# Routed expert places on Trainium2: one load instruction for the two places of a pair, without the assertion on each

## The chip, the cores and the metric

The kernel runs on one core of a Trainium2 chip. The metric is the device time of one execution in microseconds, lower is better; a kernel's time is the median of its runs. The core's engines are named as in the profile: PE is TensorE (PEld its weight loads, PEldq and PEq its instruction sequencer), DVE is VectorE, ACT is ScalarE, POOL is GpSimd, SP is SyncE, which issues DMAs.

## The reference

Two blocks of attention, each followed by the same feed-forward layer, on x of 2 x 1024 tokens of 256 numbers. The feed-forward layer is what matters here: a shared part and a routed part, in which each token goes through 2 of 8 experts.

```python
x = x + attn_a(_layernorm(x), ...)
x = x + _L0_ffn_ref(_layernorm(x), ...)
x = x + attn_b(_layernorm(x), ...)
x = x + _L0_ffn_ref(_layernorm(x), ...)

# in _L0_ffn_ref, x is (tokens, 256)
shared_out = jax.nn.silu(x @ sw1.T) * (x @ sw2.T) @ sw3.T      # 1024 hidden
scores = jax.nn.sigmoid(x @ router_w.T)
_, top_idx = jax.lax.top_k(scores + expert_bias, 2)
...                                                            # the two scores, normalised: combine (T, 8)
h12 = jnp.einsum('td,ehd->teh', flat_x, w12)                   # 2 x 128 hidden an expert
h1, h2 = jnp.split(h12, 2, axis=-1)
out_e = jnp.einsum('teh,edh->ted', jax.nn.silu(h1) * h2, w3)
routed_out = jnp.einsum('ted,te->td', out_e, combine)
return shared_out + routed_out
```

## The kernel before

A layer of the kernel is attention, then the feed-forward layer: a first part of the shared units (chunks of 512 tokens by units of 128 hidden numbers), the routed part, and the rest of the shared units with the sums of all parts. Between the two, only the routed part uses PE. It is the place that the change touches, once in each of the two layers.

The routed part sorts the 2 x 2048 (token, expert) choices by expert into slots and pads each expert's to full tiles of 128 rows. There are at most 40 tiles, worked in SPAIRS = 20 pairs a layer. Which expert a tile belongs to is known only at run time. DVE works it out for all 40 tiles (L1827 to L1833): it counts, takes the minimum with the last expert's number (7), multiplies by WIDTH = 768, the columns of one expert in the weight tiles, and casts the result to 32-bit integers in the tile `offset`, one number a tile of rows. The weights of all experts lie side by side in `wexp_h` and `wexp_l`, the high and low parts of a split in two (each product is three matmuls: high by high, low by high, high by low; helper `split_product`, L237 to L239).

For a pair i of tiles (a = 0, 1) the engines do this, step by step:

- GpSimd gathers the rows by two indirect DMAs (L816) into one of RPAIRS = 4 buffers `rows_in`; it may run ahead until a buffer's transposes are done.
- PE, `turn_rows` (L1201): four transposes, 128x128, into PSUM. ACT casts them to `rx_h` (L1422), DVE subtracts for `rx_l` (L1957).
- PE, `up_rows`: reads the two places of the pair from `offset` into registers of its sequencer (L1212), waits for `rx_l` of the pair (L1213) and for `rh` of the pair two before (L1214, through a helper on L231), and does 12 matmuls whose moving operand starts at a register's place in `wexp_h` and `wexp_l`. ACT takes the silu (`rsg`, L1428), DVE multiplies (`rh`, L1963).
- PE, `turn_hidden` (L1231): two transposes. ACT casts (`rh_h`, L1435), DVE subtracts (`rh_l`, L1970).
- PE, `down_rows`: six matmuls with the same two registers (`at.pop`). ACT copies the result to `rows_out` (L1441), one of three buffers, and issues its DMA to `outs` (L1446).

PE's stream has these four interleaved: step k is turn_rows(k), up_rows(k-1), turn_hidden(k-2), down_rows(k-3). So in PE's stream the loads of L1212 stand behind the down matmuls of the pair three before and the four transposes of the next pair, and ahead of the pair's own up matmuls. ACT's step k is: issue the DMA of rows_out(k-4), rx_h(k), rsg(k-1), rh_h(k-2), rows_out(k-3). DVE's is rx_l(k), rh(k-1), rh_l(k-2). Operands indexed by n % 2 have two buffers, and a wait on the pair two before guards each.

Behind the routed part, GpSimd gathers the outputs back (L826) once the DMAs to `outs` have landed, DVE adds them to x with their scores (L1949), and PE goes on with the shared units (L237 to L239 and L1168).

Of the kernel before, what the change touches and what calls it, by code (L numbers as in the profile page):

```python
# [32 lines left out]
NEXP = 8  # L33
# [24 lines left out]
WIDTH = 3 * E  # L58
# [169 lines left out]
def wait(eng, sem, count):  # L228

    if not isinstance(count, int) or count > 0:  # L230
        eng.wait_ge(sem, count)  # L231

def split_product(pe, out, terms):

    for n, (lh, ll, rh, rl) in enumerate(terms):
        pe.matmul(out, lh, rh, start=n == 0, stop=False)  # L237
        pe.matmul(out, ll, rh, start=False, stop=False)  # L238
        last = pe.matmul(out, lh, rl, start=False, stop=n == len(terms) - 1)  # L239
    return last  # L240

def program(nc, x, w_a, b_a, fc_a, b_fc, w_b, fc_b, w_units, router, ebias, iota, consts, slopes, krows, out):
# [15 lines left out]
    with ExitStack() as ctx:  # L259
        def sb(name, shape, dt):  # L260
            return ctx.enter_context(nc.sbuf_tensor(name, shape, dt))
# [35 lines left out]
        offset = sb("offset", [P, 2 * SPAIRS], U32)  # L297
# [30 lines left out]
        at = base[1] + 24 * kb  # L328
# [537 lines left out]
        def _(pe):  # L866
# [322 lines left out]
            def routed(f):  # L1189
                at = {}  # L1190

                def turn_rows(i):
                    n = SPAIRS * f + i
                    pe.wait_ge(rows_arrived[n % RPAIRS], 32 * (n // RPAIRS + 1))
                    if i < 2:
                        pe.wait_ge(h_done, FS * f + 2 * SHARED)
                    else:
                        pe.wait_ge(rxl_done, n - 1)
                    for a in range(2):
                        for k in range(KE):  # L1200
                            last = pe.transpose(bank[n % 2][:, 2 * P * k + P * a:2 * P * k + P * a + P],  # L1201
                                                rows_in[:, n % RPAIRS, a, P * k:P * k + P], ident)
                    last.then_inc(rtr_done, 1)

                def up_rows(i):
                    n = SPAIRS * f + i
                    if i == 0:
                        pe.wait_ge(exp_split, 2 * POOL_EXPERTS * (f + 1))
                        pe.wait_ge(exp_low_done, (NEXP - POOL_EXPERTS) * (f + 1))
                        pe.wait_ge(owner_done, f + 1)  # L1210
                    for a in range(2):
                        at[2 * i + a] = pe.value_load(offset[0:1, 2 * i + a:2 * i + a + 1], min_val=0, max_val=WIDTH * (NEXP - 1))  # L1212
                    pe.wait_ge(rxl_done, n + 1)  # L1213
                    wait(pe, rh_done, n - 1)  # L1214
                    for a in range(2):
                        ts = slice(P * a, P * a + P)
                        w = at[2 * i + a]
                        last = split_product(pe, bank[2 + n % 2][:, E * a:E * a + E], [
                            (rx_h[:, n % 2, k, ts], rx_l[:, n % 2, k, ts], wexp_h[:, bass.ds(w + E * k, E)], wexp_l[:, bass.ds(w + E * k, E)])
                            for k in range(KE)])  # L1220
                    last.then_inc(rup_done, 1)

                def turn_hidden(i):
                    n = SPAIRS * f + i
                    pe.wait_ge(rh_done, n + 1)
                    if i < 2:
                        pe.wait_ge(shared_added, 2 * NCH * f + 2)
                    else:
                        pe.wait_ge(rhl_done, n - 1)
                    for a in range(2):  # L1230
                        last = pe.transpose(bank[4 + n % 2][:, P * a:P * a + P], rh[:, n % 2, a, :], ident)  # L1231
                    last.then_inc(rht_done, 1)

                def down_rows(i):
                    n = SPAIRS * f + i
                    pe.wait_ge(rhl_done, n + 1)
                    if i < 2:
                        pe.wait_ge(shared_added, 2 * NCH * f + 4)
                    else:
                        pe.wait_ge(ry_done, n - 1)  # L1240
                    for a in range(2):
                        ts = slice(P * a, P * a + P)
                        w = at.pop(2 * i + a)
                        last = split_product(pe, bank[6 + n % 2][:, E * a:E * a + E], [
                            (rh_h[:, n % 2, ts], rh_l[:, n % 2, ts], wexp_h[:, bass.ds(w + 2 * E, E)], wexp_l[:, bass.ds(w + 2 * E, E)])])
                    last.then_inc(rdown_done, 1)

                for k in range(SPAIRS + 3):
                    if k < SPAIRS:
                        turn_rows(k)  # L1250
                    if 0 <= k - 1 < SPAIRS:
                        up_rows(k - 1)
                    if 0 <= k - 2 < SPAIRS:
                        turn_hidden(k - 2)
                    if k >= 3:
                        down_rows(k - 3)
# [836 lines left out]
```

## Time and profile before

| | us |
|---|---|
| median of 3 runs (1109.36 to 1112.65) | 1110.86 |
| the profiled execution | 1109.39 |
| its span, first to last instruction | 1107.6 |

| engine | busy us | share of the span | instructions |
|---|---|---|---|
| PE (matmul) | 1015.4 | 92% | 6850 |
| PEld (weight load, beside PE) | 645.5 | 58% | 6850 |
| DVE | 762.9 | 69% | 1564 |
| ACT | 588.3 | 53% | 1262 |
| POOL | 401.8 | 36% | 426 |

The mean granted clock of TensorE is 0.986 of full speed. The span is that of one execution, and 1.8 us of its time lie around it. Register work, waits and DMA issues of a sequencer are not counted as busy; a view of one source line shows them, with a q behind the engine's name. Matmuls are pipelined, and the recorded durations overlap: the distance between two starts tells more than a duration. "Idle before" is time in which an engine had no recorded work, and the name behind the arrow is what ended it; "issue" means that nothing which the profile shows was waited for.

### The profile page before, as it was taken

How to read it: one execution, taken by the hardware profiler on the slowest of the kernel's cores; microseconds unless marked ns; L12 is line 12 of the kernel's file. 1: busy time of each engine (PE TensorE's matmuls, PEld its weight loads, DVE VectorE, ACT ScalarE, POOL GpSimd, SP SyncE). 2: the span in 40 equal slices, each digit the busy share in tenths (PEclk: the TensorE clock that was granted, in tenths of full speed). 3: DMA queues.
4: the chain of work that ended last, by engine and by line, in shares of the span. 5: the costliest groups of instructions: out<-in, count | busy, mean ns of one | idle time of the engine just before them, and what ended most of it. 6: DMA issues, size and time to landing. Idle time of an engine off the chain costs nothing.

```text
span 1107.6 us, 20037 instructions
## 1 busy us (share of the span) xinstructions
PE 1015.4 (92%) x6850; PEld 645.5 (58%) x6850; DVE 762.9 (69%) x1564; ACT 588.3 (53%) x1262; POOL 401.8 (36%) x426
## 2 busy tenths in 40 slices
PE   4789999999999798999889999999999998899997
PEld 3433433433468678878777333344334876788786
DVE  6788888888265864438678888887863668644465
ACT  4445776777744245533244657776776432455332
POOL 3411643322527046334643012321235261352560
PEclk9989999999999999999899999999999999999989
DMA  4612111110116134532258343332210441355351
GB/s 134 183 31 60 32 40 24 41 41 13 40 49 220 43 96 149 133 115 82 62 136 205 75 67 61 71 62 52 52 25 25 129 141 49 95 158 126 111 157 48
DMA packets 66580, 94.99 MB, mean 86 GB/s; under 512 B 19621, under 2 KB 50773, under 8 KB 64423
## 3 DMA queue, kind: packets, MB, share of 16 engines
q1 hardware_dynamic: 46469, 52.28, 17.4%
q10 hardware_dynamic: 13100, 22.53, 8.2%
q0 software_dynamic: 6912, 18.88, 6.6%
q8 instruction: 58, 0.95, 0.4%
q14 instruction: 41, 0.34, 0.1%
HBM read 66.33 MB, written 26.67 MB: 84 GB/s over the span
## 4 chain that ended last, share of the span: by engine, by line
PE 70%; DVE 16%; ACT 5%; issue 5%; POOL 1%; DMA 1%; another core or an unknown queue 1%; ACTq 0%; SPq 0%; DVEq 0%; POOLq 0%
PE o_ps L1028 13%; PE st_ps L1010 11%; PE st_ps L237 7%; PE su_ps L971 7%; PE st_ps L239 6%; PE st_ps L238 6%; DVE mab L1644 5%; PE st_ps L971 3%; PE su_ps L1168 3%; PE o_ps L1168 3%; PE su_ps L1074 2%; ACT pt L1372 2%; PE su_ps L975 1%; PE st_ps L1201 1%; ACT hh L1398 1%
## 5 line engine op out<-in xcount | busy, mean ns | idle before, releaser
L1372 ACT ACTIVATE pt<-st_ps 128x512 f32<-128x512 f32 (+3 forms) x768 | 328.9, 495 | 174.8 <-PE st_ps L1010 114.7
L1010 PE MATMUL st_ps<-qs,ks 99*128 99x512 bf16 (+7 forms) x768 | 243.9, 331 | 9.4 <-ACT pt L1372 6.9
L1644 DVE TENSOR_REDUCE mab<-su_ps 128x1 f32<-128x512 f32 (+3 forms) x302 | 190.3, 660 | 23.5 <-PE su_ps L975 16.4
L735 POOL TENSOR_SCALAR_AFFINE_SELECT pt<-pt 128x512 f32<-128x512 f32 x112 | 71.1, 635 | 340.9 <-ACT pt L1372 340.9
L1028 PE MATMUL o_ps<-pt,vp 128*32 128x512 f32 (+3 forms) x1536 | 164.1, 502 | 1.9 <-POOL pt L735 1.0
L971 PE MATMUL su_ps<-ks,qs 102*128 102x512 bf16 (+7 forms) x538 | 159.8, 325 | 5.2 <-DVE mc L1644 2.9
L1010 PEld LDWEIGHTS st_ps<-qs,ks 99*128 99x128 bf16 (+1 forms) x768 | 73.5, 98 | 114.3 <-ACT pt L1372 64.3
L816 POOL DMA_INDIRECT rows_in<-rows,source x80 | 77.6, 970 | 129.8 <-DVE source L1902 60.3
L1398 ACT CAST hh<-hf 128x512 fp32r<-128x512 f32 x64 | 39.7, 620 | 148.2 <-DVE hf L1857 142.9
L1644 DVE TENSOR_REDUCE mab<-st_ps 128x1 f32<-128x512 f32 (+2 forms) x152 | 100.3, 660 | 14.0 <-PE st_ps L975 10.4
L237 PE MATMUL st_ps<-xt_h,wu 128*128 128x512 f32 x256 | 103.3, 403 | 6.9 <-DVE xt_l L1536 4.1
L238 PE MATMUL st_ps<-xt_h,wu 128*128 128x512 f32 x256 | 102.3, 399 | 0.0
L971 PEld LDWEIGHTS su_ps<-ks,qs 96*128 96x128 bf16 (+1 forms) x538 | 52.5, 98 | 84.1 <-DVE mab L1644 49.5
L239 PE MATMUL st_ps<-xt_l,wu 128*128 128x512 f32 x256 | 101.5, 396 | 0.0
L826 POOL DMA_INDIRECT back<-outs,pos x64 | 65.9, 1029 | 83.4 <-DMA outs<-rows_out 46.1
L971 PE MATMUL st_ps<-ks,qs 96*128 96x512 bf16 (+6 forms) x230 | 77.7, 351 | 5.1 <-DVE mc L1644 2.0
L1857 DVE TENSOR_TENSOR hf<-st_ps,sg 128x512 f32<-128x512 f32 x64 | 43.9, 686 | 48.1 <-PE st_ps L239 36.3
L1861 DVE TENSOR_TENSOR hl<-hf,hh 128x512 fp32r<-128x512 f32 x64 | 45.5, 712 | 42.5 <-ACT hh L1398 40.5
L1644 DVE TENSOR_REDUCE mc<-su_ps 128x1 f32<-128x512 f32 (+3 forms) x105 | 63.2, 620 | 16.9 <-PE su_ps L975 16.9
L975 PE MATMUL su_ps<-cstb 128*128 128x128 bf16 x370 | 70.6, 221 | 0.0
L1957 DVE TENSOR_TENSOR rx_l<-st_ps,rx_h 128x512 fp32r<-128x512 f32 x40 | 27.5, 691 | 54.2 <-ACT rx_h L1422 46.4
L1168 PE MATMUL su_ps<-wu,hh 128*128 128x256 f32 x256 | 53.0, 290 | 12.7 <-DVE hl L1861 12.7
(230 smaller groups left out, 2039.3 us busy)
## 6 DMA issues: line engine op xcount, KB each, us to landing
wu_raw<-w_units_dram SPq DMA_DIRECT2D x32, 384.0 KB
outs<-rows_out ACTq DMA_DIRECT2D x40, 256.0 KB
q_parts<-hml SPq DMA_DIRECT2D x16, 384.0 KB, 3.4
wexp_raw<-w_units_dram SPq DMA_DIRECT2D x16, 384.0 KB, 7.1
inv<-inverses SPq DMA_DIRECT2D x128, 32.0 KB, 1.9
rows<-xn SPq DMA_DIRECT2D x8, 512.0 KB, 6.8
qs<-q_parts ACTq DMA_DIRECT2D x10, 384.0 KB
k_parts<-hml SPq DMA_DIRECT2D x8, 384.0 KB, 2.6
```

The lines of the kernel that those rows point to most:

```text
L237: pe.matmul(out, lh, rh, start=n == 0, stop=False)
L238: pe.matmul(out, ll, rh, start=False, stop=False)
L239: last = pe.matmul(out, lh, rl, start=False, stop=n == len(terms) - 1)
L735: pool.affine_select(block, block, [[0, 4], [1, P]], ALU.is_ge, 0.0, base=0, channel_multiplier=-1).then_inc(masked, 1)
L816: pool.indirect_dma_start(rows_in[:, n % RPAIRS, a, :], None, rows, bass.IndirectOffsetOnAxis(ap=source[:, 2 * i + a:2 * i + a + 1], axis= ...
L971: last = pe.matmul(out_b[:, c0:c0 + width], query_columns(s, slice(0, rows), j0 + a, P * qt, P * qt + P), key_stack(l, s)(j0 + a)[0:rows, ...
L975: last = pe.matmul(out_b[:, c0 + width - P:c0 + width], identb, mask_q, start=False, stop=True)
L1010: last = pe.matmul(bank[KM_BANKS[n % len(KM_BANKS)]][:, lo - CH * part:hi - CH * part], key_stack(l, s)(j)[0:rows, P * kt:P * kt + P], que ...
L1028: last = pe.matmul(o_ps[32 * j:32 * j + 32, lo:hi], vp[:, QT * b + kt, 4 * g + j if l else 4 * (g % 2), :], exponentials(s, q, lo, hi)[:, ...
L1168: last = pe.matmul(out_b, left, right, start=u == 0 and n == 0 and t % 2 == 0, stop=u == SHARED - 1 and n == 2, skip_group_check=True)
L1372: act.activation(exponentials(s, q, lo, hi)[:, j, :], bank[KM_BANKS[i % len(KM_BANKS)]][:, lo - CH * part:hi - CH * part], ACT.Exp, scale= ...
L1644: dve.tensor_reduce(to, bank[SU_BANKS[n % len(SU_BANKS)]][:, 0:share * width].rearrange("p (j k) -> p j k", j=share), AX.X, ALU.max).then_ ...
```

## The change

```diff
--- before.py
+++ after.py
@@ -1208,8 +1208,9 @@
                         pe.wait_ge(exp_split, 2 * POOL_EXPERTS * (f + 1))
                         pe.wait_ge(exp_low_done, (NEXP - POOL_EXPERTS) * (f + 1))
                         pe.wait_ge(owner_done, f + 1)
-                    for a in range(2):
-                        at[2 * i + a] = pe.value_load(offset[0:1, 2 * i + a:2 * i + a + 1], min_val=0, max_val=WIDTH * (NEXP - 1))
+                    _, (at[2 * i], at[2 * i + 1]) = nc.values_load_multi_w_load_instructions(
+                        offset[0:1, 2 * i:2 * i + 2], [mybir.EngineType.PE], min_val=0, max_val=WIDTH * (NEXP - 1),
+                        skip_runtime_bounds_check_because="VectorE takes the minimum with the last expert's place", bass_reorder=False)
                     pe.wait_ge(rxl_done, n + 1)
                     wait(pe, rh_done, n - 1)
                     for a in range(2):
```

## Rows read from the trace of the kernel before

**Rows 1.** The page, part 4: shares of the chain that ended last, by engine.

```profile
PE 70%; DVE 16%; ACT 5%; issue 5%; POOL 1%; DMA 1%; another core or an unknown queue 1%; ACTq 0%; SPq 0%; DVEq 0%; POOLq 0%
```

**Rows 2.** Routed stretches: length; busy of PE, PEld, DVE, ACT, POOL; clock; DMA; GB/s.

```profile
411.70:473.70 62.00, 56.24 (x439) 51.80 (x439) 26.66 (x56) 32.71 (x72) 28.84 (x31) 1.00 0.49 138
...
960.20:1022.60 62.40, 56.42 (x438) 51.78 (x438) 27.02 (x56) 32.60 (x72) 28.83 (x31) 1.00 0.52 137
```

**Rows 3.** PE's waits in 960.2 to 1022.7 us: us in total, times, longest.

```profile
PE st_ps L237 <- issue: 4.5, 16, 0.6
...
PE su_ps L237 <- issue: 0.4, 1, 0.4
```

**Rows 4.** Line 1212, PE's sequencer: ns min/median/max, first and last start.

```profile
L1212 PEldq TENSOR_LOAD <-offset x80: 295/301/602, 408.1 to 1021.8; - x80
L1212 PEldq FUSED_REGOPS  x80: 151/151/165, 408.6 to 1022.1; - x80
L1212 PEldq SEQ_ASSERT  x80: 18/18/28, 408.9 to 1022.3; - x80
```

**Rows 5.** The same line's loads between 449.1 and 450.6 us.

```profile
L1212 PEldq TENSOR_LOAD <-offset x2: 296/302/308, 449.2 to 449.9; - x2
```

**Rows 6.** Timeline of PE, steady pair: start us, us, operation, [idle before <-releaser].

```profile
449.93 0.60 PE L1201 MATMUL st_ps<-cst,rows_in 128*128 128x128 f32 x4
...
450.74 0.38 PE L237 MATMUL st_ps<-wexp_h,rx_h 128*128 x1 [0.21 <-issue]
...
452.27 0.38 PE L1231 MATMUL o_ps<-cst,rh 128*128 128x128 f32 x2
452.40 0.36 PE L237 MATMUL su_ps<-wexp_h,rh_h 128*128 x1
...
453.21 0.60 PE L1201 MATMUL st_ps<-cst,rows_in 128*128 128x128 f32 x4
...
454.01 0.38 PE L237 MATMUL st_ps<-wexp_h,rx_h 128*128 x1 [0.20 <-issue]
```

**Rows 7.** Two other sequencer lines about that pair, as in rows 4.

```profile
L231 PEldq EVENT_SEMAPHORE  x1: 51/51/51, 450.5 to 450.5; - x1
...
L237 PEldq FUSED_REGOPS  x6: 42/46/51, 450.6 to 452.1; - x6
```

**Rows 8.** Timeline of PE: first up matmul of pairs 0 and 19, both layers.

```profile
411.68 0.38 PE L237 MATMUL st_ps<-wexp_h,rx_h 128*128 x1 [1.51 <-DVE rx_l L1957]
...
473.65 0.38 PE L237 MATMUL st_ps<-wexp_h,rx_h 128*128 x1 [0.59 <-DVE rh L1963]
...
960.16 0.38 PE L237 MATMUL st_ps<-wexp_h,rx_h 128*128 x1 [1.50 <-DVE rx_l L1957]
...
1022.61 0.38 PE L237 MATMUL st_ps<-wexp_h,rx_h 128*128 x1 [0.50 <-DVE rh L1963]
```

**Rows 9.** Timelines of ACT and DVE behind the down matmuls of a steady pair.

```profile
450.35 0.58 ACT L1441 COPY rows_out<-su_ps 128x512 f32<-128x512 f32 x1 [0.51 <-PE su_ps L239]
...
451.43 0.59 ACT L1422 CAST rx_h<-st_ps 128x512 fp32r<-128x512 f32 x1 [0.49 <-ACT rows_out L1441]
...
452.05 0.69 DVE L1957 TENSOR_TENSOR rx_l<-st_ps,rx_h 128x512 fp32r<-128x512 f32 x1 [1.69 <-issue]
```

**Rows 10.** Timeline of GpSimd: a second gather of a pair.

```profile
452.05 0.94 POOL L816 DMA_INDIRECT rows_in<-rows,source  x1 [0.30 <-issue]
```

**Rows 11.** Timelines of PE and ACT, pair 3.

```profile
415.88 0.60 PE L1201 MATMUL st_ps<-cst,rows_in 128*128 128x128 f32 x4
...
418.29 0.59 ACT L1422 CAST rx_h<-st_ps 128x512 fp32r<-128x512 f32 x1 [0.41 <-remote]
...
420.48 0.38 PE L237 MATMUL st_ps<-wexp_h,rx_h 128*128 x1 [0.59 <-DVE rh L1963]
```

**Rows 12.** PE behind the second stretch: length, busy, granted clock, DMA; its first matmul.

```profile
1053.00:1060.00 7.00, 6.12 (x21) 0.51 0.35 108
...
1053.88 0.58 PE L1168 MATMUL o_ps<-wu,hh 128*128 128x256 f32 x1 [3.39 <-DVE hl L1861]
```

## The prediction

> **What bounds the kernel now.** I read the page's chain first [rows 1]: TensorE (PE) holds 70% of it and 5% is "issue", time in which no semaphore explains the idle engine. The change touches one stretch of each layer, the routed pairs, so the second view is the busy table of those two stretches, 411.7 to 473.7 and 960.2 to 1022.6 us [rows 2]. PE is busy for 56.2 of 62.0 and 56.4 of 62.4 us, at a granted clock of 1.00 in both, while DVE has 27 and ACT 33 us of work there. So PE sets the pace, but it is not full. Third, PE's waits in such a stretch [rows 3]: 4.5 us of idle time ahead of the first up matmul of a pair (L237), in 16 pieces, end by "issue", and no producer is named. Something on PE's own sequencer is late.
>
> Fourth, that line's sequencer work [rows 4]: on L1212 each of the 80 values costs a TENSOR_LOAD (301 ns at the median, 602 at most), a FUSED_REGOPS (151 ns) and a SEQ_ASSERT (18 ns). The steady pair whose up matmuls start at 450.74 shows how these lie in time [rows 5, 6]. The sequencer starts the first load at 449.2 and the second at 449.9; then come the wait of L231 (51 ns) and the address computation on L237 (46 ns) [rows 7], and only at 450.74 the first matmul. From the first load to that matmul: 1.5 us. Meanwhile the array works off what had been queued (down matmuls, then four transposes from 449.93).
>
> **What a pair costs and what of it is a hole.** From the timeline [rows 6], start to start: 12 up matmuls 450.74 to 452.27, 1.53 us; two transposes of the hidden rows to 452.40, 0.13; six down matmuls to 453.21, 0.81; four transposes of rows to the next up matmul at 454.01, 0.80. The sum is the period, 3.27. Four transposes without a hole would take 0.35: two take 0.13, and two more add 0.60 - 0.38 = 0.22 (durations of the x4 and x2 groups). So the hole is 0.45 in this pair, and a pair without it takes 2.82. (The idle time printed beside a row is smaller, since recorded matmuls overlap.)
>
> Over a stage [rows 8]: 19 periods from pair 0 to pair 19 take 473.65 - 411.68 = 61.97 us in layer 0 and 1022.61 - 960.16 = 62.45 us in layer 1. They hold 19 ups, 18 hidden transposes, 17 downs and 18 row transposes: 19 x 1.53 + 18 x 0.13 + 17 x 0.81 + 18 x 0.35 = 51.5 us. Holes: 10.5 and 11.0 us. In layer 1, 0.4 us stands ahead of a down matmul instead [rows 3] and is left out: 21.1 us in 38 pairs, 0.56 each. Pair 0 of each layer waits for rx_l (its row says so [rows 8]), so its loads are hidden and gain nothing.
>
 Five of the eight go: a load 0.30, register work 0.30, assertions 0.04, hand-overs 5 x 0.06 = 0.30, together 0.94. The path from load to matmul falls to 0.56 us.
>
> Is that short enough? Without a hole the up matmul would start at 449.93 + 0.35 = 450.28, 1.04 us after the load's start. That is the cover, and 0.56 fits with almost 0.5 to spare. The trace has no load of two registers. Bounds: 0.30 (no more than one) and 0.60 (twice one). I take the lower, nearest to the row with the same reader and tile; with the upper the path is 0.86, still covered. Even if both FUSED_REGOPS stay, path 0.56 + 0.30 + 0.12 = 0.98, it just fits. So the size of what is removed does not matter: the gain is the hole, not the 0.94 us of sequencer time. If the cover went (a pair whose array has nothing queued), 0.56 us would show; that is pair 0, which waits for rx_l anyway. No wait is added or moved, nothing is issued on another queue, and ACT, DVE and GpSimd are untouched.
>
> The Trainium skill ("DMA: Bandwidth & Descriptors", Latency and other measured facts) gives a register load a floor of about 600 ns, which several loads at once are to amortise; the 301 ns of [rows 4] are below that. Its page "Runtime: NRT & Kernel Launch" (Instruction fetch mechanics) speaks against the merge: some 200 ns a register even in bulk, for loads from HBM. By the first the merge saves half of the loads' time, by the second nothing of it; as the cover takes either, the sum would be the same but for pairs with a slow load.
>
> **What is late next.** (a) The subtraction that makes rx_l. In the steady state ACT copies rows_out at 450.35, after the down matmuls, then issues its DMA, casts rx_h at 451.43, and DVE makes rx_l from 452.05 for 0.69, to 452.74 [rows 9]; its pair starts at 454.01. Two holes gone bring that start to 453.1; rx_l plus 0.14 of hand-over is 452.9. It holds, with 0.2 us to spare. (b) GpSimd needs 0.94 + 0.30 us a gather [rows 10], 2.5 a pair, under 2.82, and runs three pairs ahead. (c) The first pairs. Transposes of pair 3 end at 415.88 + 0.60 = 416.48, but ACT casts them only at 418.29, after an idle time whose releaser is not seen [rows 11]: 1.8 us, where in the steady pairs ACT's own queue explains the time. Then 0.59 of cast and 0.69 of subtraction give rx_l at 419.60, for a start at 420.48. The three holes gone by then (some 1.9 us) can't all be had: about 0.75 of slack and 0.45 to 0.55 by which the cause itself moves. I charge 0.6 there and 0.4 for the pair after it, 1 us a layer, 2 in all.
>
> Sum: 21.1 - 2 = 19 us less. What follows a stage (last pairs, shared units, the gathers of outputs) hangs on its end by semaphores and moves with it. Against the profiled execution, 1109.39 us (span 1107.6), that gives 1090.4; against the median, 1110.86, it gives 1091.9. I forecast the latter.
>
> **Rivals.**
> A. The data chain binds. If the lag of the first pairs, or a part of it, stays in the steady state, the 0.2 us of spare in (a) is gone and each period keeps about 0.25 us of its hole, ended by DVE or ACT instead of issue. For it: pairs 3 and 4 do it. Against: the later rows. Gain 38 x 0.25 = 10: 1101.
> B. It doesn't do what it says: only the assertions go, and two loads and their register work stay. Path 1.5 - 0.04 - 0.12 = 1.34, hole 0.3, gain 38 x 0.16 = 6: 1105.
> C. The time is absorbed behind the stage: a weight load or gather with a date of its own takes back up to all of it. Against: the first waits behind the stages follow matmuls and ACT. 1108 to 1111.
> D. Slower: a load of two registers costs far more than two loads. The path is then 0.26 plus the load, so it is as long as now at a load of 1.24 us. At 1.5, two and a half times the longest seen [rows 4], each pair loses 0.26 us: 38 x 0.26 = +10, 1121. Nothing in the trace is near that.
>
> The clock is a term of both signs: behind the second stage PE idles 3.4 us and from 1053 to 1060 is granted 0.51, the 1.2 GHz level [rows 12]; that stretch starts elsewhere or vanishes when all moves by 10 or 19 us. Seven us at half clock are 3.5 us of work, so I allow 3.5 either way.
>
> **How the numbers follow.** Forecast 0.68 (its own range 1086 to 1096), A 0.14, B 0.06, C 0.07, D 0.05. Low end: all 21.1, the clock stretch gone, 1086. High end reaches past A, 1102. A measurement of this kernel can tell 0.3%, 3.3 us, from no change; forecast, A and B are faster (0.88), C is the same (0.07), D slower (0.05).
>
> **What would show it.** Right: one TENSOR_LOAD a pair, 40 in all, no SEQ_ASSERT and no FUSED_REGOPS on the load's line; stages (first up matmul of pair 0 to that of pair 19) near 52.5 us; period near 2.82; "issue" gone from PE's waits. Wrong: periods above 2.9 with DVE or ACT as the releaser (A), two loads left (B), stages shorter but the span not (C), a load above 1.2 us (D).

## The result, and the profile after

| | before | after |
|---|---|---|
| median of 10 runs, us | 1111.43 (1107.77 to 1115.67) | 1101.34 (1098.66 to 1107.24) |
| ratio to before, 95% interval | | 0.9917 [0.9896, 0.9939] |
| the profiled execution, us | 1109.39 | 1102.83 |
| its span, us | 1107.6 | 1101.0 |

The medians are 10.1 us apart, and by the ratio the change takes 0.8%; 19 us, 1.7%, were forecast. The sign was right and the time lies in the range, but the forecast gain is about twice the measured one.

The page of the changed kernel, parts 1 and 4, beside [rows 1]: PE does the same work, and the chain is one point less "issue" and one more DVE.

```profile
PE 1010.6 (92%) x6850; PEld 644.2 (59%) x6850; DVE 760.8 (69%) x1564; ACT 585.1 (53%) x1262; POOL 402.5 (37%) x426
...
PE 69%; DVE 17%; ACT 5%; issue 4%; POOL 1%; DMA 1%; another core or an unknown queue 1%; ACTq 1%; SPq 0%; DVEq 0%; POOLq 0%
```

The two routed stages (length; busy of PE, PEld, DVE, ACT, POOL; clock; DMA; GB/s), beside [rows 2]. Each is about 5 us shorter, at the same clock. PE is busy for 54.0 of 57.2 us, where 52.5 us of length had been forecast.

```profile
412.10:469.30 57.20, 54.03 (x438) 51.56 (x438) 25.39 (x55) 30.46 (x71) 28.92 (x31) 1.00 0.53 149
958.60:1015.80 57.20, 53.94 (x439) 51.56 (x439) 25.40 (x56) 30.57 (x71) 28.86 (x31) 1.00 0.55 149
```

The first up matmul of pairs 0 and 19, beside [rows 8], and in the first stage of pairs 7 and 16 too: 469.34 - 412.12 = 57.22 us and 1015.78 - 958.58 = 57.20 us, against 61.97 and 62.45. The two stages give 4.75 + 5.25 = 10.0 us, the whole of the median's gain. (In this one execution the time outside the stages is 3.4 us longer than in the profiled execution before; that part differs from run to run by about as much.)

```profile
412.12 0.38 PE L237 MATMUL st_ps<-wexp_h,rx_h 128*128 x1 [1.50 <-DVE rx_l L1958]
...
434.36 0.38 PE L237 MATMUL st_ps<-wexp_h,rx_h 128*128 x1 [0.39 <-DVE rh L1964]
...
461.23 0.38 PE L237 MATMUL st_ps<-wexp_h,rx_h 128*128 x1
...
469.34 0.38 PE L237 MATMUL st_ps<-wexp_h,rx_h 128*128 x1
...
958.58 0.38 PE L237 MATMUL st_ps<-wexp_h,rx_h 128*128 x1 [1.50 <-DVE rx_l L1958]
...
1015.78 0.38 PE L237 MATMUL st_ps<-wexp_h,rx_h 128*128 x1
```

The same two pairs in the first stage of the kernel before:

```profile
433.85 0.38 PE L237 MATMUL st_ps<-wexp_h,rx_h 128*128 x1
...
463.89 0.38 PE L237 MATMUL st_ps<-wexp_h,rx_h 128*128 x1 [0.25 <-issue]
```

So the 19 periods of a stage don't gain alike. In us, first and second stage, with two kernels of the experiments below in which plain copies replace the gathers:

| | first seven periods | next nine | last three |
|---|---|---|---|
| before | 22.2, 23.1 | 30.0, 29.5 | 9.8, 9.8 |
| changed | 22.2, 22.2 | 26.9, 26.9 | 8.1, 8.1 |
| changed, copied rows | 18.4, 18.2 | 25.8, 26.0 | 8.1, 8.1 |
| before, copied rows | 21.5, 21.7 | 29.7, 29.6 | 9.7, 9.7 |

The first seven periods gain nothing in the first stage and 0.9 us in the second. A pair in the middle goes from 3.3 us to 2.99, and the last three pairs lose all of their holes.

L1211 on PE's sequencer, beside [rows 4]: one load a pair, no FUSED_REGOPS and no SEQ_ASSERT on that line. But the load of two registers takes 532 ns at the least and 732 at the median, not 300.

```profile
L1211 PEldq TENSOR_LOAD <-offset x40: 532/732/1187, 408.5 to 1014.7; - x40
```

PE's waits in the first stage (us in total, times, longest), beside [rows 3]: the 4.5 us of "issue" ahead of the up matmuls (st_ps, L237) are gone. What is left ahead of the up matmuls ends with rx_l or rh, work of DVE; 1.5 of the 2.0 us on rx_l are pair 0's. Most holes are too short to be listed.

```profile
PE st_ps L237 <- DVE rx_l L1958: 2.0, 2, 1.5
PE o_ps L1232 <- issue: 1.0, 1, 1.0
PE st_ps L237 <- DVE rh L1964: 1.0, 2, 0.6
```

The timeline of PE, pairs 13 to 15, beside [rows 6]. The up matmuls of pair 14 start 0.41 us behind the start of the transposes ahead of them (454.47, 454.88): almost the 0.35 of a full array. For pairs 13 and 15 it is 0.71 and 0.70 (451.29 to 452.00, 457.35 to 458.05): a hole of 0.35.

```profile
451.29 0.60 PE L1201 MATMUL st_ps<-cst,rows_in 128*128 128x128 f32 x4
...
452.00 0.38 PE L237 MATMUL st_ps<-wexp_h,rx_h 128*128 x1
...
454.47 0.60 PE L1201 MATMUL st_ps<-cst,rows_in 128*128 128x128 f32 x4
...
454.88 0.38 PE L237 MATMUL st_ps<-wexp_h,rx_h 128*128 x1
...
457.35 0.60 PE L1201 MATMUL st_ps<-cst,rows_in 128*128 128x128 f32 x4
...
458.05 0.38 PE L237 MATMUL st_ps<-wexp_h,rx_h 128*128 x1
```

What ended the hole of pair 15 is on ACT and DVE, beside [rows 9]. The row transposes of pair 15, started at 454.47, end at 455.07, yet ACT starts its cast at 456.61, after 0.91 us without work and with no releaser named. DVE then makes rx_l until 457.23 + 0.69 = 457.92, and the up matmuls start 0.13 us later. That is the lag of [rows 11], 1.5 us here, and now it is in the steady state.

```profile
456.61 0.59 ACT L1423 CAST rx_h<-st_ps 128x512 fp32r<-128x512 f32 x1 [0.91 <-remote]
...
457.23 0.69 DVE L1958 TENSOR_TENSOR rx_l<-st_ps,rx_h 128x512 fp32r<-128x512 f32 x1 [1.82 <-issue]
```

GpSimd's gathers in the same stretch, beside [rows 10]. Two stand back to back, then there is a pause of 0.97 us; the first ones start at 447.35, 450.51, 453.67 and 456.84, a period of 3.16 us, though GpSimd itself needs 2.5 and the array 2.82. PE itself goes on at 2.99 us a pair here, since rows lie ready in the other buffers.

```profile
447.35 0.94 POOL L816 DMA_INDIRECT rows_in<-rows,source  x1 [0.99 <-PE st_ps L1201]
448.60 0.94 POOL L816 DMA_INDIRECT rows_in<-rows,source  x1 [0.30 <-issue]
450.51 0.94 POOL L816 DMA_INDIRECT rows_in<-rows,source  x1 [0.97 <-PE st_ps L1201]
451.76 0.95 POOL L816 DMA_INDIRECT rows_in<-rows,source  x1 [0.30 <-issue]
453.67 0.94 POOL L816 DMA_INDIRECT rows_in<-rows,source  x1 [0.97 <-remote]
454.92 0.95 POOL L816 DMA_INDIRECT rows_in<-rows,source  x1 [0.30 <-issue]
456.84 0.94 POOL L816 DMA_INDIRECT rows_in<-rows,source  x1 [0.98 <-remote]
```

Each first gather waits for the update of PE's semaphore by the row transposes. Those had ended at 449.06 (448.46 + 0.60) for the gather at 450.51. By the semaphore records of the trace the update came at 450.25: 0.71 us behind the end of the gather ahead of it (448.60 + 0.94 = 449.54), 1.19 behind the matmul that makes it, and 0.26 ahead of the next gather. From this came **theory G**: while a gather of GpSimd is under way, PE's semaphore updates are held up. It closes a loop, update, 0.26, two gathers 2.20, 0.71, next update: 3.17 us.

The semaphore records bear out the loop, but not that every gather holds every update. In this stretch the updates that fall into the first 0.35 us of a pair's first gather come at once (up matmuls that ended at 447.68, 450.52 and 453.69: 0.01 us late). The held ones end later, and for transposes the hold grows from pair 12 to pair 16: 0.83, 1.19, 1.52, 1.52 and 1.81 us, as PE is faster than the gathers.

The long holds stand at the start of a stage, where four gathers follow one another without a pause. After the burst from 418.96 to 422.71 + 0.94 = 423.65, the updates of four pieces of PE's work, which had ended between 422.09 and 424.66, all come between 424.83 and 425.09. The up matmuls ahead of them had ended at 421.87 (their update isn't among the records), and ACT starts its silu of them at 424.81, after 3.36 us without work. This is in the longest period of the stage, 5.11 us:

```profile
422.71 0.94 POOL L816 DMA_INDIRECT rows_in<-rows,source  x1 [0.30 <-issue]
...
424.81 0.38 ACT L1429 ACTIVATE rsg<-st_ps 128x256 f32<-128x256 f32 x1 [3.36 <-PE st_ps L239]
```

The kernel before has the same loop, and it can be seen there once one knows where to look. Gathers of its first stage, early and late:

```profile
421.67 0.94 POOL L816 DMA_INDIRECT rows_in<-rows,source  x1 [0.96 <-remote]
...
428.06 0.94 POOL L816 DMA_INDIRECT rows_in<-rows,source  x1 [0.99 <-PE st_ps L1201]
...
447.44 0.94 POOL L816 DMA_INDIRECT rows_in<-rows,source  x1 [1.06 <-PE st_ps L1201]
...
450.80 0.94 POOL L816 DMA_INDIRECT rows_in<-rows,source  x1 [1.17 <-PE st_ps L1201]
```

Early, a few us behind the lag of [rows 11], the gathers of a pair are 3.2 us apart ((428.06 - 421.67) / 2); late, 3.36, with a pause of more than 0.97. In the steady state the sequencer's path (3.27 us a pair) was a little slower than the loop, and transposes that ended at 450.53 had their update at once.

### The profile page after: what moved, and what is told of

Read it like the earlier page. It is cut to its first block, busy times and chain, and to the rows that moved or that the text cites. A ratio compares the mean times of both kernels' runs of the same rounds, so it can differ in the third digit from the quotient of the medians.

```text
span 1101.0 us, 19837 instructions
## 1 busy us (share of the span) xinstructions
PE 1010.6 (92%) x6850; PEld 644.2 (59%) x6850; DVE 760.8 (69%) x1564; ACT 585.1 (53%) x1262; POOL 402.5 (37%) x426
## 4 chain that ended last, share of the span: by engine, by line
PE 69%; DVE 17%; ACT 5%; issue 4%; POOL 1%; DMA 1%; another core or an unknown queue 1%; ACTq 1%; SPq 0%; DVEq 0%; POOLq 0%
PE o_ps L1028 13%; PE st_ps L1010 11%; PE su_ps L971 7%; PE st_ps L237 6%; PE st_ps L239 6%; PE st_ps L238 6%; DVE mab L1645 5%; PE st_ps L971 3%; PE su_ps L1168 3%; PE o_ps L1168 3%; PE su_ps L1074 2%; ACT pt L1373 2%; DVE hf L1858 2%; PE su_ps L975 1%; DVE hl L1862 1%
## 5 line engine op out<-in xcount | busy, mean ns | idle before, releaser
L237 PE MATMUL st_ps<-xt_h,wu 128*128 128x512 f32 x256 | 103.1, 403 | 6.9 <-DVE xt_l L1537 4.1
L971 PEld LDWEIGHTS su_ps<-ks,qs 96*128 96x128 bf16 (+1 forms) x538 | 52.5, 98 | 83.8 <-DVE mab L1645 48.7
L1392 ACT ACTIVATE sg<-st_ps 128x512 f32<-128x512 f32 x64 | 38.1, 596 | 54.1 <-PE st_ps L239 39.9
```

The lines of the kernel that those rows point to most:

```text
L971: last = pe.matmul(out_b[:, c0:c0 + width], query_columns(s, slice(0, rows), j0 + a, P * qt, P * qt + P), key_stack(l, s)(j0 + a)[0:rows, ...
```

## The experiments

The length of a stage is always taken as above, from the first up matmul of pair 0 to that of pair 19. Ratios are to the kernel before on the same chip. The theories: L, the longer load takes up the cover; B, PE's updates wait while its own sequencer does register arithmetic; G as above. The kernels with fixed places, copied rows and half the gathers leave out what the routing asks for, and their routed sum is wrong.

| kernel | stages, us | median, us | ratio [95%] |
|---|---|---|---|
| before | 61.97, 62.45 | | 1 |
| changed | 57.22, 57.20 | 1101.34 | 0.9917 [0.9896, 0.9939] |
| changed, again | 56.35, 56.66 | 1097.76 | 0.9930 [0.9907, 0.9954] |
| two loads, unchecked | 57.88, 58.86 | 1102.7 | 0.9933 [0.9908, 0.9958] |
| one load, checked | 61.43, 61.46 | 1108.37 | 0.9987 [0.9962, 1.0011] |
| fixed places | 57.54, 57.78 | 1103.42 | 0.9955 [0.9936, 0.9973] |
| changed, copied rows | 52.35, 52.27 | 1094.02 | 0.9866 [0.9848, 0.9884] |
| before, copied rows | 60.91, 60.94 | 1102.69 | 0.9982 [0.9957, 1.0008] |
| half the gathers | 51.28, 51.42 | 1085.57 | 0.9821 [0.9775, 0.9867] |
| three gathers | 80.82, 81.30 | 1147.67 | 1.0400 [1.0351, 1.0448] |
| split trigger | 56.53, 56.59 | 1096.40 | 0.9932 [0.9909, 0.9955] |
| trigger by rx_l | 64.70, 64.80 | 1115.84 | 1.0074 [1.0047, 1.0101] |
| five buffers | 57.59, 57.52 | 1099.06 | 0.9949 [0.9928, 0.9970] |

The kernel before had a median of 1111.43 beside the changed one; 1109.5 beside two loads, one load checked, fixed places and the changed kernel with copied rows; 1104.92 beside the kernel before with copied rows, half the gathers, three gathers and the split trigger; and 1105.9 beside the last two rows and the changed kernel again.

### Which half of the change does it

Two loads a pair, both unchecked:

```diff
-                    _, (at[2 * i], at[2 * i + 1]) = nc.values_load_multi_w_load_instructions(
-                        offset[0:1, 2 * i:2 * i + 2], ...)
+                    for a in range(2):
+                        _, (at[2 * i + a],) = nc.values_load_multi_w_load_instructions(
+                            offset[0:1, 2 * i + a:2 * i + a + 1], ...)
```

> The changed kernel, but each place of a pair loaded by an instruction of its own, still without the assertions. In the changed kernel the load of two took 0.73 us at the median (0.53 to 1.19), and the two stages 57.2 us each where 52.5 was forecast. Theory L (the long load eats the cover): two loads of 0.30 give a path of some 0.9 us and stages of 54 to 55 us, 1096. Theory G (while a gather of GpSimd is in flight, PE's semaphore updates and register loads are held up, and rx_l comes late): the holes come from elsewhere, so stages of 57 us as with the merged load, 1101; each load about 0.30 outside a gather, longer inside.

```profile
L1212 PEldq TENSOR_LOAD <-offset x80: 294/308/780, 408.5 to 1014.9; - x80
```

The loads of one take 308 ns at the median again, and the time is that of the changed kernel: its own ratio of 0.9933 against 0.9917 and 0.9930. Its stages are 0.7 to 2.5 us longer, more than the up to 0.9 us by which two profiles of the changed kernel differ (57.2 and 56.4 to 56.7); so the merge may be worth a little, but the ratios can't show it. Theory L is out: with a shorter load no hole closed.

One load, with its checks:

```diff
-                        skip_runtime_bounds_check_because="...", bass_reorder=False)
+                        bass_reorder=False)
```

> The changed kernel with the run-time check of both bounds kept behind the merged load. It separates the merge from the removal of the assertions. If the merge alone does the work: stages near 57 us, 1101. If the removed assertions and their register work do it: the path from load to matmul is 0.73 + 2 x 0.2 longer than the load, about 1.4 us, close to the 1.5 of before, and the stages stay above 60 us, 1108.

```profile
L1211 PEldq TENSOR_LOAD <-offset x40: 532/542/1044, 406.4 to 1021.3; - x40
L1211 PEldq FUSED_REGOPS  x80: 151/151/165, 407.2 to 1022.2; - x80
L1211 PEldq SEQ_ASSERT  x80: 18/18/32, 407.4 to 1022.4; - x80
```

The FUSED_REGOPS and SEQ_ASSERT are back, 80 of each, so they are the check, as the prediction took them to be. With them the merge alone is worth 0.5 and 1.0 us of the stages, and its ratio can't be told from 1. What the change gives comes in the main from leaving the check out.

### Is it PE's sequencer, or the gathers

No loads and no register arithmetic in the stage:

```diff
-                    _, (at[2 * i], at[2 * i + 1]) = nc.values_load_multi_w_load_instructions(...)
+                    at[2 * i] = at[2 * i + 1] = WIDTH * (i % NEXP)
```

> The changed kernel with no load at all and a fixed expert for each pair, so that PE's sequencer has neither loads nor address arithmetic in the routed stage (the routed sum uses the wrong expert weights). Theory L: nothing is left to hold the array up, stages of 51.5 to 53 us, 1092. Theory B (PE's semaphore updates wait while its sequencer does register arithmetic): the same, and the updates of the transposes come within 0.1 us of their ends. Theory G: the updates stay late by 0.5 us and more beside gathers, ACT's cast and DVE's subtraction with them, and the stages stay at 55 us or more, 1098.

Nothing is gained over the changed kernel: stages of 57.5 and 57.8. By the semaphore records the up matmuls' updates are late by 1.5 us in pairs 7, 9, 11 and 13 of the first stage, and by 0.56 on average of all recorded. Theory B is out with it. The gathers, four in a row (two pairs), then a pause of 1.54:

```profile
450.06 0.94 POOL L816 DMA_INDIRECT rows_in<-rows,source  x1 [1.53 <-PE st_ps L1201]
...
456.30 0.94 POOL L816 DMA_INDIRECT rows_in<-rows,source  x1 [1.54 <-PE st_ps L1201]
```

450.06 to 456.30 are 6.24 us for two pairs, 3.12 each: nearly the loop's 3.17, though two of PE's updates now come at a time. PE again goes faster than that in these nine periods, 3.1 us each.

Rows without gathers, for the changed kernel and for the one before:

```diff
-                        pool.indirect_dma_start(rows_in[:, n % RPAIRS, a, :], None, rows, ...).then_inc(rows_arrived[n % RPAIRS], 16)
...
+                        sp.dma_start(rows_in[:, n % RPAIRS, a, :], rows_v[:, (2 * i + a) % TT, :]).then_inc(rows_arrived[n % RPAIRS], 16)
```

> The changed kernel with the indirect gathers of rows replaced by plain copies of the same size from SyncE's queue, in the same four buffers under the same waits (the rows are those of fixed tokens, so the routed sum is wrong). GpSimd issues nothing in the stage. Theory G: PE's updates are prompt, the load of two takes 0.53 us, stages of 52 to 54 us, 1094. Theories L and B: nothing changes on PE's sequencer, so stages of 57 us, 1101.

The first and last pair of its first stage, 52.35 us apart, and its load line:

```profile
413.52 0.38 PE L237 MATMUL st_ps<-wexp_h,rx_h 128*128 x1 [1.50 <-DVE rx_l L1965]
...
465.87 0.38 PE L237 MATMUL st_ps<-wexp_h,rx_h 128*128 x1
```

```profile
L1218 PEldq TENSOR_LOAD <-offset x40: 532/815/1192, 409.9 to 1005.6; - x40
```

The stages are within the 52.5 us of the forecast, and 0.8 above the 51.5 of a stage without holes. In both stages all 160 recorded updates of PE come within 0.01 us of the matmul's recorded end; in the changed kernel the transposes' updates were 0.68 us late on average. One expectation of G missed: the loads are as long as before, 815 ns at the median, without any gather in the stage. So what stretches the load is something else, and the array doesn't mind it.

> The kernel before with the same replacement: rows by plain copies from SyncE's queue, of fixed tokens (the routed sum is wrong). Loop theory: before, a pair took 3.27 us because of the sequencer's path, a little more than the 3.17 that the gathers' loop takes (see the run with three gathers), so the gathers cost hardly anything there; without them the path of 1.5 us stays and the stages take 60 to 61 us, 1107. If the gathers cost the kernel before as much as they cost the changed one, stages of 57, 1100.

60.9 us: before, the gathers cost 1.1 to 1.5 us a stage, after the change 4.9, and 3.9 of these stand in the first seven periods. Together the four kernels make a table: the change is worth 8.6 us a stage (60.9 to 52.3) where no gathers run and 5.0 (62.2 to 57.2) where they do. The time of this kernel was forecast at 1107 and is 1102.7; its ratio, 0.9982, is what to compare, and it can't be told from 1.

### The size of the loop

One gather a pair, both tiles made from its rows:

```diff
-                    for a in range(2):
+                    for a in range(1):
                         pool.indirect_dma_start(rows_in[:, n % RPAIRS, a, :], ...
```

> The changed kernel with one gather a pair in place of two; both tiles of a pair are made from the same rows (the routed sum is wrong). Loop theory: an update of the transposes starts the next gathers 0.26 us later, and PE's next updates come no sooner than 0.71 us behind their end, so a period is at least 0.26 + 0.95 + 0.71 = 1.92 us with one gather; the array's 2.82 decides, stages 52 to 53 us, 1093. If gathers hurt by their number alone (half as many, half the loss): stages of 55 us, 1097.

```profile
445.02 0.94 POOL L816 DMA_INDIRECT rows_in<-rows,source  x1 [1.85 <-PE st_ps L1201]
447.82 0.94 POOL L816 DMA_INDIRECT rows_in<-rows,source  x1 [1.86 <-PE st_ps L1201]
```

2.80 us apart, the array's own period. Stages of 51.3 to 51.4, the bound of the array. "Half the gathers, half the loss" would have been 54 to 55.

But the reason isn't the one expected, a loop of 1.92 us. By theory G the updates of the up matmuls would be held here too: they end 0.21 us behind the end of a gather, and an update was expected no sooner than 0.71 behind it. Yet all 153 recorded updates of PE come 0.01 us late (seven are not recorded; the silu behind them starts as soon as for the others). So gathers that stand alone, 2.80 us apart, hold none of PE's updates. Updates were held only where gathers follow one another by 0.30 us; whether it is their closeness or their number that does it, no run parts.

Three gathers a pair:

```diff
+                    pool.indirect_dma_start(spare[:, n % RPAIRS, :], None, rows.rearrange("t (h p) -> (t h) p", h=2), ...
+                        ap=source[:, 2 * i:2 * i + 1], axis=0)).then_inc(rows_arrived[n % RPAIRS], 16)
```

> The changed kernel with a third gather for each pair, 128 rows of 512 bytes into a spare tile that nobody reads. Loop theory: a period is 0.26 + 0.95 + 1.25 + 1.25 + 0.71 = 4.42 us while gathers last (16 pairs), so each stage grows by some 16 x 1.25 = 20 us, to 75 to 77, 1140. If only GpSimd's own rate counts (3 x 1.25 = 3.75 us a pair): 16 x 0.58 = 9, stages of 65 to 67, 1120.

First and last gather of a burst of six (two pairs), and the first of the next:

```profile
463.44 0.94 POOL L817 DMA_INDIRECT rows_in<-rows,source  x1 [1.78 <-remote]
...
469.68 0.94 POOL L819 DMA_INDIRECT spare<-rows,source  x1 [0.30 <-issue]
...
472.43 0.94 POOL L817 DMA_INDIRECT rows_in<-rows,source  x1 [1.81 <-remote]
```

463.44 to 472.43 are 8.99 us for two pairs, 4.50 each, against 4.42 by the loop and 3.75 by GpSimd's own rate; GpSimd rests 1.8 us of each 9. The stage grew by 24 us where the loop had given 20, so the rate of GpSimd alone is out. That the gathers bunch by two pairs was not foreseen: an update held up over a burst is soon followed by the next, and both release a pair of gathers.

The second gather behind another event:

```diff
                     for a in range(2):
+                        if a and i >= RPAIRS:
+                            pool.wait_ge(rup_done, n - RPAIRS)
```

> The changed kernel; the second gather of a pair waits in addition for the up matmuls that follow in the step (rup_done), so that the two gathers no longer stand back to back. Loop theory: each PE update now starts one gather and waits behind the one before: 2 x (0.26 + 0.95 + 0.46 to 0.71) = 3.3 to 3.8 us a period, above 3.17, so stages of 59 to 66 us, 1105 to 1118: slower. If it helps to spread the gathers (half of the hold at a time): stages of 54 to 56, 1096.

```profile
445.99 0.94 POOL L818 DMA_INDIRECT rows_in<-rows,source  x1 [0.93 <-PE st_ps L239]
447.23 0.94 POOL L818 DMA_INDIRECT rows_in<-rows,source  x1 [0.30 <-issue]
449.10 0.94 POOL L818 DMA_INDIRECT rows_in<-rows,source  x1 [0.92 <-PE st_ps L239]
```

Neither: the time is that of the changed kernel. The two gathers of a pair are parted now, but the gathers still run in twos. 445.99 is the second gather of pair 14, started by the update of up matmuls. 447.23 is the first gather of pair 15; the update that it waits for was there by then, so it follows after 0.30 us. The second gather of pair 15 comes at 449.10. The period is 3.11. It tells nothing about gathers that stand alone; half the gathers does.

A later trigger:

```diff
-                        pool.wait_ge(rtr_done, n - RPAIRS + 1)
+                        pool.wait_ge(rxl_done, n - RPAIRS + 1)
```

> The changed kernel; GpSimd starts the gathers for a freed buffer when DVE has made rx_l of that pair (rxl_done), 1.3 us behind the transposes' update, where now the update itself starts them. Loop theory: an update of PE gets through behind the second gather (0.71 us after its end) or, if it is waiting already, behind the first (0.46 us after its end). If only the second counts, the period is 1.3 + 0.26 + 2.20 + 0.71 = 4.5 us and the stages take over 70 us, 1130; if the gap behind the first gather lets the transposes' update pass, 1.3 + 0.26 + 0.95 + 0.46 = 2.97 us and stages of 54 to 55, 1096. If the trigger does not matter: 57, 1101.

The first gather of a burst of four, and of the next burst:

```profile
447.40 0.94 POOL L816 DMA_INDIRECT rows_in<-rows,source  x1 [2.53 <-DVE rx_l L1958]
...
454.69 0.94 POOL L816 DMA_INDIRECT rows_in<-rows,source  x1 [2.60 <-DVE rx_l L1958]
```

447.40 to 454.69 are 7.29 us for two pairs, 3.65 each, and the kernel is slower than before. Both numbers expected were wrong, again because two pairs go in one burst. But nothing was added to any engine's work, and GpSimd rests 2.6 us of each 7.3. Between 416 and 480 us PE waits for rx_l 8.9 us in 7 pieces, and never for rows. The updates that a burst of four holds come 1.1 to 1.3 us behind the end of its last gather. Moving the start of the gathers by one semaphore costs 7.5 us a stage: the gathers' start is a link in what sets the pace.

Five buffers for the gathered rows in place of four, and the changed kernel once more beside it:

```diff
-RPAIRS = 4
+RPAIRS = 5
```

> The changed kernel with five buffers for gathered rows in place of four (2 KB a partition more), so that 15 pairs a stage are gathered behind an update of PE, not 16. Loop theory: one period of 3.17 us becomes one of 2.82, 0.35 us a stage, and the hold-ups of the first pairs shift a little: stages of 56 to 57 us, 1100. If the stages were short of rows: more than 1 us a stage, 1098 or less.

> The changed kernel itself, on the same chip as the two others, as their yardstick: 0.990 to 0.994 of the kernel before, stages of 57 us.

The fifth buffer gives nothing: stages of 57.5 to 57.6 beside 56.4 to 56.7 of the changed kernel on the same chip, 0.9949 beside 0.9930. The stage isn't short of rows. The changed kernel repeats its result. No variant that computes the reference beat it.

## Why the prediction was right or wrong

**The holes and their cause: right in the main.** Where no gather interferes, the change closes 8.6 us of a stage's 10.5 to 11.0 us of holes, and the stage takes 52.3. Another 1.1 to 1.5 us of them came from the gathers already, so not all of the 21.1 us were the sequencer's.

**FUSED_REGOPS and SEQ_ASSERT as one check: right.** The checked load has two of each, and dropping them is what pays. The prediction said that the size of what is removed doesn't matter as long as it fits the cover; between two loads and one, both unchecked, the ratios agree.

**The load of two registers: missed, without harm.** The value taken was 0.30 us and the upper bound 0.60; it is 0.53 at the least and 0.73 at the median. The path from load to matmul was put at 0.56 us; by the prediction's own 0.26 us beside the load it is 0.99 at the median, just within the cover of 1.04. It cost nothing that could be measured: without any load the stages were no shorter, and with one gather a pair the period is the array's 2.80 with a load of 0.77 at the median.

**(a) The subtraction holds with 0.2 us to spare: right by itself.** The copied rows show the chain of ACT and DVE keeping up with 2.8 us a pair.

**(b) GpSimd needs 2.5 us a pair, under 2.82: right as far as it goes, and where the cause was overlooked.** The number was right (2 x 1.25), and no row came late. But the gathers were weighed only as work on GpSimd. That several in a row hold up PE's updates, and with them ACT, DVE and then PE, was put at nothing.

**(c) 1 us a stage for the first pairs: the failed step.** The place was right and the size was not. The 1.8 us of [rows 11] were seen, called a lag without a known releaser, and charged once, for pair 3 and the pair after it, with part of the gain kept. But the lag comes from the gathers and returns with each burst: two periods of the first stage grew, from 3.72 and 3.53 us to 4.07 and 5.11. What stayed of a stage's holes is 57.2 - 51.5 = 5.7 us and not 1. The gathers hold 4.9 of it, against the same kernel with copied rows: 3.9 in the first seven periods, 0.9 to 1.1 in the next nine, nothing in the last three. Over both stages, 21.5 us of holes before less 11.4 is 10.1.

**Rival A: its price was met in part by luck.** It gave 1101, which is the result, and it named the lag's staying and DVE as the releaser, as happened. But it took an even remainder of 0.25 us in each of 38 periods, with the gain as 38 x 0.25; of holes of 0.56 each, keeping 0.25 would have gained 38 x 0.31 = 12. What the gathers keep is 0.56 us a period in the first seven, 0.11 in the next nine and none in the last three. What spoke against it, that the later rows showed no lag, was half right: later pairs had little to lose. B (the assertions alone) and D (a load above 1.24 us) did not happen; no load was longer than 1.19. C neither: the stages' 10.0 us arrive in the median.

**The clock** played no part: 0.986 in both profiled executions.

## What to carry to other kernels

When a sequencer's path is removed, what comes next may be a loop of semaphores through other engines; so take the loop's whole time round, and not each engine's busy time. A lag of an engine's semaphore without a releaser that shows at the start of a stage is a sign of it: find out which event it goes with, and count how often that event comes, before a price is put on it for one pair. Split a stage's time into its first, middle and last periods before the cause is told: here the middle gained 0.3 us a pair and the start next to nothing. Where PE paces a stage and GpSimd gathers for it, fewer gathers in a row can be worth as much as a shorter instruction stream: the change alone gave 0.8%, and with half of the gathers 1.8% in all.

## What the runs showed of the hardware

- PE's semaphore updates are late around gathers of GpSimd that follow one another (indirect DMAs, 128 rows of 1 KB, 0.30 us apart). Without gathers 160 of 160 come 0.01 us behind the matmul's end, and with single gathers 2.80 us apart 153 of 153 recorded do. With two in a row the transposes' updates were up to 2.35 us late, 0.68 on average; in a steady pair the held update came 0.71 us behind the end of the second gather, and behind bursts of four (later trigger) 1.1 to 1.3 us behind the last. Updates that fell early into the first gather were not held.
- All recorded updates of ACT and DVE are 0.01 us late. In the changed kernel only 195 of their 280 are recorded, but DVE's rx_l starts within 0.03 us of the cast's end in each of the nine pairs whose cast has no update on record. With copied rows none is missing.
- Which part of a gather does this, the making of its descriptors, their fetch or the rows' arrival, and why a single one doesn't, stays open. The Trainium skill ("DMA: Bandwidth & Descriptors", Latency and other measured facts) offers traffic at the rings of software-made descriptors as a best guess for two slow DMA engines; that the same traffic holds up PE is possible, and no run here shows it.
- A register load of one number took 0.30 us, of two 0.53 at the least. The second register adds 0.23 us. The Trainium skill ("Runtime: NRT & Kernel Launch", Instruction fetch mechanics) states some 200 ns a register even in bulk, for loads from HBM; for this load from SBUF the runs agree. The 600 ns of the Trainium skill ("DMA: Bandwidth & Descriptors", Latency and other measured facts) are no floor here.
- The load of two takes 0.73 to 0.82 us at the median in the changed kernels, with gathers or without; in the checked kernel, where the stream is slower, 0.54. What stretches it was not tried.
- A bounds check of one register value costs PE's sequencer 0.15 + 0.02 us and the hand-overs: from the end of a pair's first load to the start of its second 0.34 us with the check, 0.06 without (two loads, unchecked), at the median.
